# Self attention's sum of probabilities carried through all key tiles, and three blocks of work at new places in a hand-written order

## The chip, the cores and the metric

The kernel runs on one core of a Trainium2 chip. The metric is the device time of one execution in microseconds (us). The core's engines have their own instruction streams and meet only through semaphores: TensorE (PE; its weight loads are PEld), VectorE (DVE), ScalarE (ACT), GpSimd (POOL) and the queues that issue transfers (SPq, ACTq).

## The reference, cut to what matters

One decoder layer on x of 8 batches x 512 tokens x 512 features, 16 heads of 32:

```python
x = x + attn(layernorm(x), Wv, bv, Wo, bo)        # q = k = v = layernorm(x) @ Wv.T + bv
x = x + xattn(ctx, layernorm(x), b, seq_len)      # keys, values = halves of ctx; masked beyond seq_len
x = x + ffn(layernorm(x), w_gate, w_up, w_down)   # (silu(x @ wg.T) * (x @ wu.T)) @ wd.T, hidden 1536
# in both attentions, per head: softmax(q @ k.T / sqrt(32)) @ v over 512 keys
```

A softmax needs, per query, the sum of its exponentials over the 512 keys, the denominator.

## The kernel before

**Tiling.** Tokens are four tiles of 128 (`T`), features four of 128 (`KD`), heads four groups of four (`G`, `HG`). `probs` holds the exponentials of one group: four key tiles `kt` x four heads x 512 queries, keys on the partitions, in float32. So the sum over keys goes across partitions. GpSimd adds pairs of key tiles into one (two instructions of 128x1024 a pair, L1028), and TensorE multiplies the sum with `ones` (L658), four matmuls of 32 output rows and 512 columns at a time.

**Slots.** Everything runs in one order, written by `layout()` (L110) and walked by each engine for its own steps. It counts slots. A batch has 166: self attention (SA) 0 to 63, a middle part 64 to 101, cross attention (CA) 102 to 165 (called ca 0 to 63). Within a slot the kinds come in the order maxima, probs, AFTER, OTHER, FFN. A slot has

- one "maxima" step: a score matmul (L609), which VectorE reduces to the negated row maximum (L934), through two buffers, so that the matmul of one slot needs the reduction of two slots before; SA's run 28 slots ahead of its probs, thus from ca 36 to SA slot 35, CA's from slot 70 on;
- in SA and CA one "probs" step: the score matmul again (L625) and its exponential on ScalarE (L785), also through two buffers;
- every fourth slot "values" (L637, L643): exponentials times values for one key tile. For group g with first slot `at` = 16g they stand at at+5, +9, +13, +17 for kt 0 to 3.

**Denominators.** After the values of kt 1 and kt 3 GpSimd adds: kt 0 into 1 (at+9), kt 2 into 3 (at+17). Two products follow, `denom` half 0 at at+19 and half 1 at at+22 (L132), summed in PSUM. `den_copy` (L809) brings them to SBUF.

**Behind a group of SA.** VectorE takes reciprocals (`divide`, at+24, +25, L940), GpSimd multiplies (L1036, at+25), `fold` (at+27) splits the product in two float16 parts, the high one on ScalarE (L814), the low one on GpSimd (L1040). The output projection `out_proj` (at+31 to +34, L686) waits for the low part, then `out_add`, and the second layer norm (`stats`, `rstd` on GpSimd, `scale` L902, `norm` transposes L570, `norm_lo` L910).

**Other streams.** The feed forward of batch b-1 (`ffn_pieces`, 65 pieces a batch: 48 of gate or up L703, 16 of down L720, one of norm transposes) is dealt out, one piece a slot, from SA slot 19 of batch b; slots with `out_proj`, `proj` or `norm` are skipped (L200). The first layer norm of batch b+1 has its statistics at ca 0 and 1, its scaling at ca 3 to 8, its transposes at ca 6 to 10, and the projection `proj` (L582) at ca 9 to 24; from ca 28 the transfers fill the stacks from which SA's score matmuls read (`stack_proj`). The third layer norm's statistics stand at SA slot 12 of the next batch, behind `back_add` (L1048, GpSimd, slot 11), which completes CA's output; its scaling at slots 15 and 16.

**Banks.** Everything but scores and values shares three PSUM banks (`work`, L358), given out in the order of the steps.

## Time and profile before

| | us |
|---|---|
| median of 3 runs | 1987.17 (1986.63 to 1987.86) |
| the profiled execution | 1985.78 |
| its span, first to last instruction | 1984.0 |
| mean granted TensorE clock | 0.953 of full |

| engine | busy us | share of the span |
|---|---|---|
| PE | 1756.2 | 89% |
| DVE | 1251.6 | 63% |
| ACT | 907.3 | 46% |
| POOL | 938.5 | 47% |

The span holds eight batches. From the second on they repeat: SA's first slot of batch 3 starts at 742.0 us and that of batch 4 at 976.1 us, so a batch takes 234.1 us. Batch 0 has no feed forward beside it, and the last feed forward runs alone at the end. A matmul's recorded time is longer than its spacing, as matmuls are pipelined: costs are read from start to start. All times inside a batch are those of batch 3.

### The profile page before, as it was taken

The numbers are of one execution on the slowest core, as the hardware profiler recorded it, in microseconds if no ns is written. First come the engines' busy times: TensorE is split into PE (matmuls) and PEld (weight loads), VectorE is DVE, ScalarE is ACT, GpSimd is POOL, SyncE is SP. The second block draws the span as 40 slices with busy tenths as digits, with TensorE's granted clock in tenths as the row PEclk, the third lists the DMA queues.
The fourth block names the chain that finished last, engine by engine and source line by source line (L and its number), as shares of the span: only waits on it lengthen the run. The fifth ranks groups of instructions, "written<-read, shape, count | busy, mean of one in ns | idle before, by whom it ended". The sixth has DMA issues, their size and how long they took to land.

```text
span 1984.0 us, 34665 instructions
## 1 busy us (share of the span) xinstructions
PE 1756.2 (89%) x13632; PEld 873.2 (44%) x13632; DVE 1251.6 (63%) x2155; ACT 907.3 (46%) x1807; POOL 938.5 (47%) x714
## 2 busy tenths in 40 slices
PE   3876989999899998999989998999989999899869
PEld 2232326553355424553355533655345542555246
DVE  4746666486666766577664866658665776747433
ACT  1362555435553455524644255533555345542632
POOL 1152456534574256633655246642556426653632
PEclk9786999999999999999989999999989999999979
DMA  4543132112311033110421123110340104111000
GB/s 133 122 131 103 24 89 55 46 27 46 84 48 44 20 51 103 30 45 12 91 76 45 28 33 94 49 45 20 49 105 23 46 18 84 57 40 28 6 1 22
DMA packets 109396, 107.86 MB, mean 54 GB/s; under 512 B 38297, under 2 KB 87833, under 8 KB 108209
## 3 DMA queue, kind: packets, MB, share of 16 engines
q1 hardware_dynamic: 107186, 105.37, 21.8%
q8 instruction: 109, 1.79, 0.4%
q10 hardware_dynamic: 2048, 0.27, 0.1%
q14 instruction: 53, 0.43, 0.1%
HBM read 46.58 MB, written 8.41 MB: 28 GB/s over the span
## 4 chain that ended last, share of the span: by engine, by line
PE 59%; DVE 18%; POOL 10%; issue 4%; ACT 3%; DMA 3%; SPq 2%; POOLq 0%; ACTq 0%; DVEq 0%
PE work L703 10%; PE score_a L609 9%; POOL probs L1028 8%; DVE negmax L934 8%; PE work L720 8%; PE score_b L625 6%; PE attn L643 5%; PE attn L637 5%; PE work L658 5%; PE work L686 4%; PE work L582 4%; DVE bst L886 2%; DVE den L940 2%; DMA q_stack<-pqT 2%; PE work L570 2%
## 5 line engine op out<-in xcount | busy, mean ns | idle before, releaser
L934 DVE TENSOR_REDUCE negmax<-score_a 128x1 f32<-128x512 f32 x1024 | 674.2, 683 | 279.3 <-PE score_a L609 275.0
L1028 POOL TENSOR_TENSOR probs<-probs 128x1024 f32<-128x1024 f32 x256 | 599.3, 2363 | 529.7 <-PE attn L637 303.2
L785 ACT ACTIVATE probs<-score_b 128x512 f32<-128x512 f32 x1024 | 594.1, 597 | 551.7 <-PE score_b L625 545.7
L609 PE MATMUL score_a<-k_stack,q_stack 99*128 99x512 f16 (+1 forms) x1024 | 412.6, 404 | 121.7 <-DVE negmax L934 88.2
L625 PE MATMUL score_b<-q_stack,k_stack 100*128 100x512 f16 (+1 forms) x1024 | 398.8, 391 | 28.2 <-ACT probs L785 25.3
L609 PEld LDWEIGHTS score_a<-k_stack,q_stack 99*128 99x128 f16 (+1 forms) x1024 | 100.6, 98 | 381.8 <-DVE negmax L934 263.7
L1054 POOL TENSOR_TENSOR hid<-hraw,hid 128x256 f16<-128x256 f32 x192 | 135.1, 704 | 281.1 <-ACT hid L830 281.1
L703 PE MATMUL work<-x3T,wg 128*128 128x256 f16 x1536 | 204.0, 277 | 5.5 <-DVE x3T L910 5.5
L703 PE MATMUL work<-x3T,wu 128*128 128x256 f16 x1536 | 205.1, 277 | 0.0
L720 PE MATMUL work<-wd,hid 128*128 128x512 f16 x768 | 180.9, 379 | 0.5 <-DVE hraw L980 0.5
L703 PEld LDWEIGHTS work<-x3T,wu 128*128 128x128 f16 x1536 | 149.1, 99 | 61.8 <-issue 27.0
L703 PEld LDWEIGHTS work<-x3T,wg 128*128 128x128 f16 x1536 | 148.2, 99 | 63.4 <-issue 27.2
L976 DVE SCALAR_TENSOR_TENSOR th<-th,work 128x256 f32<-128x256 f32 x192 | 78.7, 410 | 137.7 <-ACT th L825 137.4
L830 ACT ACTIVATE hid<-hraw 128x256 f16<-128x256 f32 x192 | 79.6, 415 | 153.6 <-DVE hraw L980 153.6
L643 PE MATMUL attn<-probs,v_self 128*32 128x128 f32 x4096 | 149.8, 290 | 0.0
L658 PE MATMUL work<-probs,ones 128*32 128x512 f32 x1024 | 137.5, 609 | 11.5 <-POOL probs L1028 11.5
L625 PEld LDWEIGHTS score_b<-q_stack,k_stack 100*128 100x128 f16 (+1 forms) x1024 | 100.9, 99 | 103.0 <-ACT probs L785 45.7
L643 PEld LDWEIGHTS attn<-probs,v_self 128*32 128x32 f32 x4096 | 116.0, 141 | 53.5 <-issue 41.0
L637 PE MATMUL attn<-probs,v_ctx 128*32 128x512 f32 x1024 | 138.1, 612 | 1.0 <-ACT probs L785 1.0
L940 DVE RECIPROCAL den<-den 128x128 f32<-128x128 f32 x128 | 112.3, 919 | 35.0 <-ACT den L809 35.0
L720 PEld LDWEIGHTS work<-wd,hid 128*128 128x128 f16 x768 | 72.6, 98 | 92.8 <-issue 9.5
L582 PE MATMUL work<-wv,actT 128*128 128x512 f16 x384 | 103.9, 385 | 3.7 <-issue 3.7
(73 smaller groups left out, 1433.9 us busy)
## 6 DMA issues: line engine op xcount, KB each, us to landing
k_stack<-pqT SPq DMA_DIRECT2D x192, 128.0 KB
q_stack<-pqT SPq DMA_DIRECT2D x96, 128.0 KB
xin<-in_x SPq DMA_DIRECT2D x32, 256.0 KB, 5.1
res<-in_x SPq DMA_DIRECT2D x8, 1024.0 KB, 5.2
v_ctx<-in_ctx SPq DMA_DIRECT2D x8, 1024.0 KB, 6.2
keyT<-in_ctx_kT SPq DMA_DIRECT2D x32, 256.0 KB, 3.3
out<-res SPq DMA_DIRECT2D x32, 256.0 KB, 2.0
q_stack<-actT SPq DMA_DIRECT2D x96, 64.0 KB
```

Of the source, the lines that this page charges most:

```text
L582: last = nc.tensor.matmul(bank_of(key), actT[:, a, k, P * t:P * (t + 1)], wv[:, c, k, :], start=k == 0 and n == 0, stop=k == KD - 1 and n ...
L609: nc.tensor.matmul(score_a[:, n % 2, :], q_stack[0:K_MAX[x_], g, j, P * t:P * (t + 1)], k_stack[0:K_MAX[x_], g, j, :], start=True, stop=Tr ...
L625: nc.tensor.matmul(score_b[:, n % 2, :], k_stack[0:rows, g, j, P * kt:P * (kt + 1)], q_stack[0:rows, g, j, :], start=True, stop=True).then ...
L637: last = nc.tensor.matmul(attn[DH * j:DH * (j + 1), :], head_values(x_, kt, g, j), probs[:, kt, j, :], start=kt == 0, stop=kt == T - 1)
L643: last = nc.tensor.matmul(attn[DH * i:DH * (i + 1), P * j:P * (j + 1)], head_values(x_, kt, g, j), probs[:, kt, j, P * i:P * (i + 1)], sta ...
L658: last = nc.tensor.matmul(bank_of(key)[DH * i:DH * (i + 1), :], ones[:], summed, start=half == 0, stop=half == 1)
L703: last = nc.tensor.matmul(bank_of(key)[:, HALF * half:HALF * (half + 1)], wt[:, k, P * m:P * (m + 1)], x3T[:, a, k, :], start=k == 0 and a ...
L720: last = nc.tensor.matmul(bank_of(key), hid[:, a, m, P * tt:P * (tt + 1)], wd[:, m, :], start=m == 0 and a == 0, stop=m == MH - 1 and a == 1)
L785: nc.scalar.activation(probs[:, kt, j, :], score_b[:, n % 2, :], ACT.Exp, scale=(1.0 / (SP_ * SP_ * DH ** 0.5), 1.0 / CA_SCORE)[x_]).then_ ...
L934: nc.vector.tensor_reduce(negmax[:, g % 2, T * j + t:T * j + t + 1], score_a[:, n % 2, :], AX_X, ALU.max, negate=True).then_inc(max_done, 1)
L940: nc.vector.reciprocal(den[:, P * q:P * (q + 1)], den[:, P * q:P * (q + 1)]).then_inc(inverted, 1)
L1028: nc.gpsimd.tensor_tensor(probs[:, kt, j:j + 2], probs[:, kt - 1, j:j + 2], probs[:, kt, j:j + 2], ALU.add).then_inc(sums, 1)
```

## The change

- In SA the sum is carried: GpSimd adds kt 0 into 1 (at+9), 1 into 2 (at+13), 2 into 3 (at+17), six instructions in place of four, and one `denom` product (at+22) is left. `divide` moves to at+26, +27, `fold` to at+29, `out_proj` to at+33 to +36 for groups 0 and 1 and to at+33 and +34, two parts a slot, for groups 2 and 3. ScalarE's waits before it overwrites `probs` follow.
- The first layer norm writes its result over `xin`; its statistics and scaling move into the middle part (slots 66 to 84), its transposes to ca 10 to 13, `proj` to ca 14 to 29, `stack_proj` to ca 33 on. The load of the next x into `xin` moves from SA slot 30 to 5.
- The feed forward skips slots with `values` too.
- SA's maxima run 22 slots ahead in place of 28: from ca 42 to SA slot 41. CA's stay.
- The third layer norm's statistics start at SA slot 13, in two halves.

```diff
@@ -45,10 +45,12 @@
 PERIOD = 2 * PHASE + MID
-LEAD = 28
+LEAD = {SA: 22, CA: 28}
...
 LAG = 2
-NORM2 = 40
+LATE = 4
+OUT_AT = 33
+PROJ_AT = 14
@@ -82,10 +84,18 @@
     if x == SA:
-        return sa_slot(b, i - LEAD)
-    if i >= LEAD:
-        return ca_slot(b, i - LEAD)
-    return mid_slot(b, MID - PHASE // 2 + i)
+        return sa_slot(b, i - LEAD[SA])
+    return ca_slot(b, i - LEAD[CA] - (LATE if i < LEAD[CA] else 0))
+def out_slot(g, k):
+    return OUT_AT + (k if g < 2 else k // 2)
+def norm2_slot(g):
+    return out_slot(g, KD - 1) + 6
@@ -129,20 +139,22 @@
                 put(at + 18, AFTER, ("evacuate", b, x, g))
-                put(at + 19, AFTER, ("denom", b, x, g, 0))
+                if x == CA:
+                    put(at + 19, AFTER, ("denom", b, x, g, 0))
...
                     for q in range(T):
-                        put(at + 24 + q // 2, OTHER, ("divide", b, g, q))
-                    put(at + 27, OTHER, ("fold", b, g))
+                        put(at + 26 + q // 2, OTHER, ("divide", b, g, q))
+                    put(at + 29, OTHER, ("fold", b, g))
                     for k in range(KD):
-                        put(at + 31 + k, OTHER, ("out_proj", b, g, k))
-                    put(at + 35, OTHER, ("out_add", b, g))
-                    put(at + 36, OTHER, ("stats", 2, b, g), ("rstd", 2, b, (g,)))
-                    put(at + 38, OTHER, ("scale", 2, b, g))
-                    put(at + NORM2, OTHER, ("norm", 2, b, g))
-                    put(at + NORM2 + 1, OTHER, ("norm_lo", 2, b, g))
+                        put(at + out_slot(g, k), OTHER, ("out_proj", b, g, k))
+                    done = at + out_slot(g, KD - 1) + 1
+                    put(done, OTHER, ("out_add", b, g))
+                    put(done + 1, OTHER, ("stats", 2, b, g), ("rstd", 2, b, (g,)))
+                    put(done + 3, OTHER, ("scale", 2, b, g))
+                    put(at + norm2_slot(g), OTHER, ("norm", 2, b, g))
+                    put(at + norm2_slot(g) + 1, OTHER, ("norm_lo", 2, b, g))
@@ -150,45 +162,46 @@
             put(sa_slot(b, 3), OTHER, ("load_v", b))
-            put(sa_slot(b, 11), OTHER, ("load_x", b))
+            put(sa_slot(b, 12), OTHER, ("load_x", b))
...
         if b + 1 < B:
-            put(sa_slot(b, 30), OTHER, ("load_ordered", b + 1))
+            put(sa_slot(b, 5), OTHER, ("load_ordered", b + 1))
...
             for g in range(G):
-                at = sa_slot(b, max(UNITS * tile + NORM2 + 2, UNITS * (g + 1) + 1))
+                at = sa_slot(b, max(UNITS * tile + norm2_slot(tile) + 2, UNITS * (g + 1) + 1))
...
             for t in range(T):
-                put(ca_slot(b, t // 2), OTHER, ("stats", 1, b + 1, t))
-            put(ca_slot(b, 1), OTHER, ("rstd", 1, b + 1, (0, 1, 2, 3)))
+                put(mid_slot(b, 2 + 2 * t), OTHER, ("stats", 1, b + 1, t))
+            put(mid_slot(b, 9), OTHER, ("rstd", 1, b + 1, (0, 1, 2, 3)))
             for t in range(T):
-                put(ca_slot(b, (3, 4, 7, 8)[t]), OTHER, ("scale", 1, b + 1, t))
-                put(ca_slot(b, (6, 7, 9, 10)[t]), OTHER, ("norm", 1, b + 1, t))
-                put(ca_slot(b, (7, 8, 10, 11)[t]), OTHER, ("norm_lo", 1, b + 1, t))
-                at = ca_slot(b, 9 + KD * t)
+                put(mid_slot(b, 11 + 3 * t), OTHER, ("scale", 1, b + 1, t))
+                put(ca_slot(b, 10 + t), OTHER, ("norm", 1, b + 1, t))
+                put(ca_slot(b, 11 + t), OTHER, ("norm_lo", 1, b + 1, t))
+                at = ca_slot(b, PROJ_AT + KD * t)
...
                 put(at + KD + 1, OTHER, ("proj_t", b + 1, t))
-                put(at + KD + 2, OTHER, ("proj_lo", b + 1, t))
+                put(at + KD + 2, UNIT, ("proj_lo", b + 1, t))
             for g in range(G):
-                put(max(ca_slot(b, 28), ca_slot(b, UNITS * (g + 1) + 1)), AFTER, ("stack_proj", b + 1, g))
-        at = ca_slot(b, UNITS * 3 + 28)
-        for t in range(T):
-            put(at + t // 2, OTHER, ("stats", 3, b, t))
-        put(at + 1, OTHER, ("rstd", 3, b, (0, 1, 2, 3)))
+                at = max(PROJ_AT + KD * T + 3, UNITS * (g + 1) + 1)
+                put(ca_slot(b, at), AFTER, ("stack_proj", b + 1, g))
+        at = ca_slot(b, UNITS * 3 + 29)
+        for half in (0, 1):
+            put(at + 2 * half, OTHER, ("stats", 3, b, 2 * half), ("stats", 3, b, 2 * half + 1),
+                ("rstd", 3, b, (2 * half, 2 * half + 1)))
         for t in (0, 1):
-            put(at + 3 + t, OTHER, ("scale", 3, b, t))
-            put(at + 5 + t, OTHER, ("norm", 3, b, t))
-            put(at + 6 + t, OTHER, ("norm_lo", 3, b, t))
+            put(at + 2 + t, OTHER, ("scale", 3, b, t))
+            put(at + 4 + t, OTHER, ("norm", 3, b, t))
+            put(at + 5 + t, OTHER, ("norm_lo", 3, b, t))
@@ -197,7 +210,7 @@
         for piece in ffn_pieces(b):
-            while any(s[0] in ("out_proj", "proj", "norm") for s in slots.get(slot, ([],) * 5)[OTHER]):
+            while any(s[0] in ("out_proj", "proj", "norm", "values") for kind in slots.get(slot, ()) for s in kind):
@@ -220,12 +233,30 @@
+ADDS = {SA: 2 * (T - 1), CA: T}
+FIRST_SUM = {SA: 1, CA: 0}
+def adds_before(u):
+    b, r = divmod(u, 2 * G)
+    return G * (ADDS[SA] + ADDS[CA]) * b + (ADDS[SA] * r if r < G else ADDS[SA] * G + ADDS[CA] * (r - G))
+def denoms_before(u):
+    b, r = divmod(u, 2 * G)
+    return 3 * G * b + (r if r < G else G + 2 * (r - G))
...
         return step
-    if kind in ("proj", "out_proj", "gate_up", "denom") and step[-1] == 0:
+    if kind in ("proj", "out_proj", "gate_up") and step[-1] == 0:
+        return step[:-1]
+    if kind == "denom" and step[-1] == FIRST_SUM[step[2]]:
@@ -435,7 +466,13 @@
-            return 3 * (T * b + tile + 1) if ln == 2 else 2 * (b + 1)
+            if ln == 2:
+                return 3 * (T * b + tile + 1)
+            return 2 * (2 * b + tile // 2 + 1) if ln == 3 else 2 * (b + 1)
+        def normalized(ln, t):
+            return xin[:, t, :] if ln == 1 else xn[:, t % 2 + 2 * (ln == 3), :]
@@ -493,7 +530,7 @@
                     b = step[1]
-                    sp.wait_ge(normed[1], T * b)
+                    sp.wait_ge(norm_t[1], T * b)
@@ -568,7 +605,7 @@
                         last = nc.tensor.transpose(bank[:, P * k:P * (k + 1)],
-                                                   xn[:, t % 2 + 2 * (ln == 3), P * k:P * (k + 1)], ident[:])
+                                                   normalized(ln, t)[:, P * k:P * (k + 1)], ident[:])
@@ -649,14 +686,14 @@
                     key = step[:4]
-                    if half == 0:
+                    if half == FIRST_SUM[x_]:
                         claim(key)
-                    pe.wait_ge(sums, 4 * use(b, x_, g) + 2 + 2 * half)
+                    pe.wait_ge(sums, adds_before(use(b, x_, g)) + (ADDS[x_] if half else 2))
...
                         last = nc.tensor.matmul(bank_of(key)[DH * i:DH * (i + 1), :], ones[:], summed,
-                                                start=half == 0, stop=half == 1)
+                                                start=half == FIRST_SUM[x_], stop=half == 1)
@@ -772,15 +809,22 @@
                     _, b, x_, i = step
-                    kt, j = i % UNITS // HG, i % HG
+                    g, kt, j = i // UNITS, i % UNITS // HG, i % HG
...
-                    if kt % 2 == 0 and j % 2 == 0:
-                        need(act, sums, 4 * (u - 1) + kt + j // 2 + 1)
-                    elif kt % 2 and j == 0:
-                        need(act, denom_done, 2 * (u - 1) + 1 + kt // 2)
+                    if u > 0 and x_ == (CA if g == 0 else SA):
+                        if kt < T - 1 and j % 2 == 0:
+                            act.wait_ge(sums, adds_before(u - 1) + 2 * kt + j // 2 + 1)
+                        elif kt == T - 1 and j == 0:
+                            act.wait_ge(denom_done, denoms_before(u))
+                    elif u > 0:
+                        if kt % 2 == 0 and j % 2 == 0:
+                            act.wait_ge(sums, adds_before(u - 1) + kt + j // 2 + 1)
+                        elif kt % 2 and j == 0:
+                            act.wait_ge(denom_done, denoms_before(u - 1) + 1 + kt // 2)
@@ -802,7 +846,7 @@
                     key = ("denom", b, x_, g)
-                    act.wait_ge(denom_done, 2 * (use(b, x_, g) + 1))
+                    act.wait_ge(denom_done, denoms_before(use(b, x_, g) + 1))
@@ -892,9 +936,9 @@
                     dve.wait_ge(rstd[ln], rstd_count(ln, b, t))
-                    if t >= 2:
+                    if ln != 1 and t >= 2:
                         dve.wait_ge(norm_t[ln], T * b + t - 1)
-                    src, dst = (xin, res1, res2)[ln - 1][:, t, :], xn[:, t % 2 + 2 * (ln == 3), :]
+                    src, dst = (xin, res1, res2)[ln - 1][:, t, :], normalized(ln, t)
@@ -1021,10 +1065,12 @@
                     nc.gpsimd.tensor_tensor(res1[:, t, :], res1[:, t, :], bob[:], ALU.add).then_inc(bo_added, 1)
-                elif kind == "values" and step[4] % 2:
+                elif kind == "values" and (step[4] % 2 or step[2] == SA and step[4] > 0):
...
                     for j in (0, 2):
+                        if x_ == SA and kt > 1:
+                            pool.wait_ge(sums, adds_before(use(b, x_, g)) + 2 * (kt - 2) + j // 2 + 1)
...
                 elif kind == "divide" and step[3] == T - 1:

```

## Rows read from the trace of the kernel before

**Rows 1.** The page, its first section: busy us (share of the span) and instructions.

```profile
PE 1756.2 (89%) x13632; PEld 873.2 (44%) x13632; DVE 1251.6 (63%) x2155; ACT 907.3 (46%) x1807; POOL 938.5 (47%) x714
```

**Rows 2.** Stretches: us, busy PE, PEld, DVE, ACT, POOL; clock, DMA share, GB/s.

```profile
742.00:848.20 106.20, 95.71 (x964) 53.54 (x965) 62.23 (x107) 55.36 (x114) 63.50 (x48) 0.97 0.26 70
757.20:764.40 7.20, 2.15 (x6) 0.30 (x5) 5.26 (x13) 1.76 (x4) 3.10 (x4) 0.81 0.44 146
865.00:871.00 6.00, 5.97 (x26) 3.80 (x27) 4.04 (x8) 2.01 (x5) 3.89 (x5) 0.51 0.22 49
854.80:897.70 42.90, 39.57 (x255) 25.03 (x253) 34.01 (x62) 10.80 (x28) 12.06 (x19) 0.92 0.11 26
898.20:915.20 17.00, 15.07 (x83) 6.55 (x82) 16.69 (x29) 9.29 (x18) 6.06 (x4) 1.00 0.04 16
```

**Rows 3.** Timeline of PE, SA slots 26 to 29: start us, us, what [idle before].

```profile
783.72 0.38 PE L609 MATMUL score_a<-k_stack,q_stack 96*128 96x512 f16 x1
785.03 0.38 PE L609 MATMUL score_a<-k_stack,q_stack 96*128 96x512 f16 x1
787.42 0.39 PE L609 MATMUL score_a<-k_stack,q_stack 96*128 96x512 f16 x1 [0.91 <-DVE negmax L934]
...
789.27 1.11 PE L643 MATMUL attn<-probs,v_self 128*32 128x128 f32 x32
```

**Rows 4.** Timeline of PE, slots 46 to 59: one row of each kind.

```profile
817.72 0.39 PE L625 MATMUL score_b<-q_stack,k_stack 97*128 97x512 f16 x1 [1.49 <-ACT probs L785]
...
818.82 0.38 PE L625 MATMUL score_b<-q_stack,k_stack 97*128 97x512 f16 x1
...
823.98 1.07 PE L658 MATMUL work<-probs,ones 128*32 128x512 f32 x8
824.98 1.05 PE L703 MATMUL work<-x3T,wu 128*128 128x256 f16 x8
...
826.08 0.60 PE L570 MATMUL work<-ident,xn 128*128 128x128 f32 x4
828.18 0.66 PE L570 MATMUL work<-ident,xn 128*128 128x128 f32 x4 [1.49 <-DVE hraw L980]
...
839.00 1.46 PE L720 MATMUL work<-wd,hid 128*128 128x512 f16 x6
```

**Rows 5.** Timeline of POOL, slots 25 to 30.

```profile
783.02 4.67 POOL L1028 TENSOR_TENSOR probs<-probs 128x1024 f32<-128x1024 f32 x2 [0.26 <-PE attn L643]
787.64 1.27 POOL L1036 TENSOR_TENSOR attn_div<-attn_raw,den 128x512 f32<-128x512 f32 x1
788.87 0.68 POOL L1054 TENSOR_TENSOR hid<-hraw,hid 128x256 f16<-128x256 f32 x1
789.66 1.17 POOL L1040 TENSOR_TENSOR actT<-attn_div,actT 128x512 f16<-128x512 f32 x1
790.78 1.27 POOL L1023 TENSOR_TENSOR res<-res,bob 128x512 f32<-128x512 f32 x1
```

**Rows 6.** Timeline of ACT, slot 45: the fold of group 1.

```profile
816.25 0.63 ACT L814 ACTIVATE actT<-attn_div 128x512 f16<-128x512 f32 x1 [3.58 <-POOL attn_div L1036]
```

**Rows 7.** Timeline of POOL, slots 9 to 14.

```profile
753.17 4.68 POOL L1028 TENSOR_TENSOR probs<-probs 128x1024 f32<-128x1024 f32 x2 [4.13 <-PE attn L643]
757.81 1.27 POOL L1048 TENSOR_TENSOR res<-res,attn_div 128x512 f32<-128x512 f32 x1
```

**Rows 8.** Timeline of DVE, slots 13 to 17.

```profile
759.11 1.29 DVE L886 BATCH_NORM_STATS2 bst<-res 128x6 f32<-128x512 f32 x2 [2.45 <-POOL res L1048]
...
764.28 0.54 DVE L902 TENSOR_SCALAR xn<-res,mv,rs 128x512 f32<-128x512 f32 x1
```

**Rows 9.** Timeline of PE, slot 15 of SA, and ca 36.

```profile
761.04 0.39 PE L609 MATMUL score_a<-k_stack,q_stack 96*128 96x512 f16 x1 [3.33 <-DVE negmax L934]
...
948.49 0.39 PE L609 MATMUL score_a<-k_stack,q_stack 96*128 96x512 f16 x1 [1.68 <-DMA q_stack<-pqT]
```

**Rows 10.** Timeline of DVE, ca 9: a scaling while POOL adds.

```profile
909.94 2.38 DVE L902 TENSOR_SCALAR xn<-xin,mv,rs 128x512 f32<-128x512 f32 x1
```

## The prediction, written before the kernel after had run

> **What bounds the kernel now.** I read the page's first section, then busy time by stretch of one repeated batch, then the timelines where TensorE stands still. TensorE is busy for 89% of the span, VectorE for 63%, ScalarE and GpSimd for some 46% [rows 1]. In batch 3 the stretch from slot 0 to 64 takes 106.2 us with TensorE busy 95.7, and GpSimd is already busy 63.5 of them [rows 2]. So TensorE paces, and what it loses lies in a few places. In the middle part, 854.8 to 897.7, VectorE is busy 34.0 of 42.9 us by records that overlap their own gaps, and from 898.2 to 915.2, where the first layer norm stands, 16.7 of 17.0 [rows 2]: there VectorE is the pace. Two places cost twice. From 757.2 to 764.4 TensorE works 2.15 of 7.2 us, and the clock is down to a mean of 0.81; from 865.0 to 871.0, behind another idle piece, the clock is 0.51, thus 1.2 GHz in place of 2.4, and 6 us of work pass at half speed, some 3 us lost [rows 2].
>
> **The one product less.** A product of sums takes 1.00 us start to start, 823.98 to 824.98 [rows 4]. Four groups a batch: -4.0 us. It stands where TensorE is full, so I take it whole; were it covered by a VectorE stall, it would be worth nothing, so 0 to -4.
>
> **What GpSimd gets.** Two more additions a group. Two of them take 4.67 us, 4.62 until the next step starts [rows 5], so 4 x 4.62 = 18.5 us a batch. GpSimd has the room on average (63.5 of 106.2), but its queue is in order, and the place matters. The new pair for kt 2 of the next group stands at that group's slot +13 of kind AFTER; the low half of `fold` of the present group is moved to at+29, the same slot, of kind OTHER. So the fold, for which `out_proj` waits, now stands behind the additions. Before, it stood ahead of them, at +11.
>
> I count both queues from the end of the values of kt 1 (slot +9 of the next group). GpSimd: 0.2 until the first addition starts, 4.62 for the pair, 0.6 for a `hidden` step that falls here (0.68 recorded, and records overlap the next start a little), 1.2 for the multiplication of group g, 4.62 for the pair of kt 2, 1.15 for the low fold [rows 5]: 12.4 us. For group 0 the bias addition of slot 28 (1.2) and one more `hidden` (0.6) lie between: 14.2 us.
>
> TensorE until it stands before `out_proj`: a slot with maximum, probs and a gate piece takes 1.31 us (783.72 to 785.03 [rows 3]), without the maximum 1.10 (817.72 to 818.82 [rows 4]), with values and no feed forward 0.53 + 1.05 = 1.6, or 1.4 without the maximum [rows 3], a norm slot 0.96 (a transposed tile is 0.60 and more [rows 4]), a down slot 0.22 + 1.3 = 1.5 (six matmuls, recorded as 1.46 [rows 4]).
> - Group 0, slots 26 to 33: six gate slots 7.9, two values slots 3.2, and 0.5 that VectorE holds it up (four reciprocals and three maxima; 0.91 before [rows 3]): 11.5. It waits 2.7.
> - Group 1, slots 42 to 49: norm 0.96, five gate slots 5.4, two values slots 2.8: 9.1. It waits 3.3, a part of it earlier, at a probs matmul: ScalarE's high fold waits for the same multiplication (3.58 before [rows 6]) with the exponentials behind it.
> - Group 2, slots 58 to 65: norm slots 0.96 + 1.4, two gate 2.2, two down 3.0, values 2.8: 10.4. It waits 2.0.
> - Group 3: no additions follow, the middle part begins. Nothing.
> Sum 8.0, and 0.4 for the product of group 1, which now reaches its sum late: +8.4 us a batch. Bounds: 2 (if TensorE arrives 2 us later at each, as VectorE's queue could make it) and 14 (each wait 2 us longer, if `hidden` steps slip in front).
>
> **What goes away.** The two stalls of 1.49, at slot 46 behind the fold and at slot 52 where the transposes lack a bank [rows 4]: the fold's is inside the new waits now, and the transposes move behind an empty slot. With 0.4 of the 0.91 [rows 3] that is -3.4. The transfer for SA's stacks, late by 1.68 at ca 36 [rows 9], gets nine slots for eight: -1.7. Bounds for both together: 0 and -6.
>
> **Slots 9 to 19.** Additions end at 757.8, `back_add` at 759.1 [rows 7], VectorE's statistics wait 2.45 for it with the maxima behind, and TensorE stands 3.33 [rows 8, 9]. Afterwards the statistics come one slot later and in halves, but the pair of kt 2 (slot 13) follows `back_add` at once: 759.1 + 4.6 = 763.7, and only then GpSimd makes the first rstd, until 764.7, where before it was done ahead of the scaling at 764.28 [rows 8]. The stall keeps its shape; I count the first gate piece 1.1 us earlier. Bounds: -3 and +2 (x and the next x are now loaded in the same slots as the keys).
>
> **The first layer norm and the spread feed forward.** The move takes 4 statistics and 4 scalings, some 4 x 0.6 + 4 x 0.54 + 0.3 = 4.9 us of VectorE [rows 8], out of the stretch at 898.2 and puts it into that at 854.8 [rows 2]. In turn seven down pieces of the feed forward now remain behind slot 102, where two did, and those want TensorE, not VectorE. I count -1.5 in CA, whose maxima also begin six slots later, and +0.5 in the middle. The same maxima (6 x 0.22 us) are added in SA and change nothing in the sum. Bounds: -5 and +5, the whole 4.9 either way. Loads and their waits on SP only start earlier; `load_ordered` no longer waits.
>
> One rule bears on the scalings. Before, one beside GpSimd's additions took 2.38 us, another alone 0.54 [rows 8, 10]. The Trainium skill, "SBUF — State Buffer", section "Who interferes with whom", states that a VectorE instruction in a two-port mode and a GpSimd instruction exclude each other for a whole instruction. By that rule, the trace agrees, 64 more additions make more such meetings in SA, and the first layer norm's four scalings, now at slots 75 to 84, escape them. It is a rival below.
>
> **The clock.** New idle pieces of 2 to 3 us can bring the lower clock; the 5 us idle in 757.2 to 764.4 did, 1.49 alone at slots 46 and 52 did not [rows 2, 4]. I count one such fall a batch with some 4 us of work in it: +2. Bounds: 0 and +9 (three falls of 6 us, 3 us each).
>
> **The sum**, a steady batch: -4.0 + 8.4 - 3.4 - 1.7 - 1.1 - 1.5 + 0.5 + 2.0 = -0.8 us. Seven such: -6. Batch 0 has no feed forward; there the product's gain and the longer queue cancel: 0. The last feed forward alone is unchanged. The profiled execution took 1985.8 (span 1984.0), 1.4 below the median of 1987.2; a difference carries over, so 1987.2 - 6 = 1981 us.
>
> **The rivals.**
> 1. The new waits are mostly hidden: TensorE comes later to `out_proj`, for VectorE holds it in slots 26 to 33 (0.91 seen [rows 3]), and the three waits come to 5 us in place of 8.4, with no fall of the clock. -0.8 - 3.4 - 2.0 = -6.2 a batch: -43, 1944 us. For it: the slots really ran slower than my bare counts. Against: GpSimd's chain is plain addition.
> 2. Slower: the clock. TensorE's clock falls at group 0 and group 1, each time with 6 us of work at 0.51 as at 865.0 [rows 2], 3 us each plus one us for what then arrives late: 7 - 2.0 = +5 more, so +4 a batch, +29: 2016 us. It decides from more than one such fall a batch. For it: idle pieces of 3 us; against: dense work follows at once.
> 3. VectorE in the middle: all of the 4.9 us lands on its path, nothing comes back in CA: +4.4 + 1.5 - 0.8 = +5 a batch: 2023.
> 4. The port: two of the SA scalings a batch meet additions and take 1.8 us longer, and half is on the path: +1.8 - 0.8 = +1: 1994.
>
> **How the numbers follow.** Chances: my forecast 0.42, rival 1 0.22, rival 2 0.17, rival 3 0.08, rival 4 0.06, other things 0.05. What this kernel's measurement can tell from no change is about 0.2%, 4 us. My forecast's own range is 1965 to 1997; of its 0.42, 0.24 lies below 1983, 0.10 within and 0.08 above. With rival 1 faster is 0.47; with rivals 2, 3 and half of 4 slower is 0.39; the rest is 0.14. The range takes in rival 1 and rival 2 to its middle: 1945 to 2020.
>
> **What would show it.** After: additions x320 in place of x256, records of products (two an instruction) x768 in place of x1024. TensorE waiting for the low fold, L686 idle before <-POOL actT, some 6 us a batch, the rest of the 8.4 at ScalarE's exponentials, about 45 in all: right; under 30: rival 1. A mean clock under 0.945: rival 2. More wait of the score matmul for VectorE's maxima in the middle part: rival 3. Scalings of the second norm over 1.2 us in the mean: rival 4. I am wrong altogether if slots 25 to 66 don't get GpSimd nearly full.

## The result, and the profile after

| us | before | after |
|---|---|---|
| median | 1987.51 | 2022.72 (2021.51 to 2025.09, 4 runs) |
| ratio, 95% interval | | 1.0176 [1.0159, 1.0194] |
| span of the profiled execution | 1984.0 | 2020.6 |
| mean granted clock | 0.953 | 0.940 |

The kernel became 35 us slower. The prediction was 6 us faster, and 2022.7 lies outside its range (1945 to 2020). The page of after, its first section and the line by engine of the chain that ended last:

```profile
PE 1746.4 (86%) x13376; PEld 881.0 (44%) x13376; DVE 1265.5 (63%) x2155; ACT 907.9 (45%) x1807; POOL 1097.1 (54%) x794
...
PE 51%; POOL 20%; DVE 15%; issue 8%; ACT 3%; DMA 2%; SPq 1%; POOLq 0%; DVEq 0%; ACTq 0%
```

Beside [rows 1]: TensorE has 256 matmul records (two an instruction, so 128 matmuls) and 10 us less, GpSimd 80 instructions and 158.6 us more. The work removed and added is what the change says; TensorE's share of the span falls from 89% to 86%, so the time is in its waiting, and in its clock (0.953 to 0.940).

Stretches of before: batch 3 from SA slot 0 to CA's last, then its slots 12 to 24 (us, busy PE, PEld, DVE, ACT, POOL; clock, DMA share, GB/s):

```profile
742.00:976.10 234.10, 215.22 (x1705) 108.87 (x1705) 155.62 (x269) 110.57 (x226) 117.35 (x89) 0.97 0.21 51
754.80:780.00 25.20, 19.33 (x187) 10.63 (x186) 15.97 (x30) 11.13 (x22) 13.49 (x10) 0.86 0.23 70
```

The same of after, then its slots 32 to 52, then the stretch at half clock inside slots 16 to 24:

```profile
754.20:993.40 239.20, 213.75 (x1672) 109.57 (x1673) 157.23 (x269) 110.53 (x226) 137.06 (x99) 0.96 0.22 50
766.90:793.60 26.70, 20.10 (x169) 10.82 (x168) 18.21 (x30) 11.02 (x22) 19.30 (x14) 0.74 0.28 81
805.70:838.70 33.00, 27.18 (x297) 16.48 (x297) 19.68 (x31) 17.18 (x37) 29.14 (x21) 1.00 0.15 34
774.80:788.50 13.70, 10.95 (x65) 6.18 (x64) 8.58 (x13) 4.07 (x7) 10.53 (x9) 0.50 0.25 70
```

**Where a batch's time is.** To compare all kernels I split the mean period of batches 2 to 6 of each trace in three: the time in which no matmul record runs (idle); half of the time that matmuls run while the granted clock is 0.50, 1.2 GHz in place of 2.4 (what the low clock costs); and the rest, the work at full clock.

| kernel | median us | ratio to before | period | work | idle | low clock |
|---|---|---|---|---|---|---|
| before | 1987.5 | 1 | 234.0 | 209.7 | 18.9 | 5.4 |
| after | 2022.7 | 1.0176 | 238.9 | 205.5 | 25.7 | 7.8 |
| e1 moves only | 1972.0 | 0.9925 [0.991, 0.994] | 232.5 | 209.7 | 18.9 | 4.0 |
| e2 sum only | 1977.5 | 0.996 [0.9946, 0.9973] | 231.6 | 205.7 | 21.9 | 4.0 |
| e3 after, fold one slot earlier | 2071.3 | 1.0427 [1.0411, 1.0442] | 245.9 | 205.3 | 27.3 | 13.3 |
| e7 e3, filled | 2057.1 | 1.0352 [1.0336, 1.0367] | 243.3 | 208.9 | 24.5 | 10.0 |
| e14 after, low fold alone earlier | 2036.5 | 1.0252 [1.0212, 1.0291] | 241.5 | 205.2 | 26.3 | 10.0 |
| e4 after, old fold places | 2044.4 | 1.0288 [1.027, 1.0305] | 242.3 | 205.7 | 27.8 | 8.9 |
| e5 e1, old fold places | 2016.5 | 1.0147 [1.013, 1.0163] | 239.0 | 209.7 | 23.0 | 6.3 |
| e6 e1, old feed forward rule | 1957.2 | 0.9847 [0.9832, 0.9862] | 230.4 | 210.2 | 15.7 | 4.5 |
| e8 after, old feed forward rule | 2011.6 | 1.011 [1.0093, 1.0127] | 237.2 | 206.4 | 23.0 | 7.8 |
| e10 e6, old fold places | 1995.0 | 1.0032 [1.0021, 1.0043] | 235.6 | 210.7 | 20.1 | 4.8 |
| e9 e8, rstd first | 1986.1 | 0.9984 [0.9973, 0.9995] | 233.8 | 206.5 | 21.7 | 5.6 |
| e13 after, scalings together | 1999.9 | 1.0066 [1.0041, 1.0092] | 236.2 | 205.5 | 24.5 | 6.3 |
| e11 e6, `back_add` first | 1948.7 | 0.9803 [0.9786, 0.9819] | 229.4 | 210.6 | 15.8 | 2.9 |
| e12 e9, `back_add` first | 1993.1 | 1.0029 [1.0018, 1.004] | 234.4 | 206.5 | 21.4 | 6.6 |

Waits that are given below by slot, and idle times of a stretch of slots, are means of batches 2 to 6 too; rows are those of batch 3.

After against before, a batch: -4.2 work, +6.8 idle, +2.4 low clock, +5.0 in all, 35 us over seven batches. The prediction had -4.0, +1.2 and +2.0.

Groups of after: line engine op, out<-in, count | busy us, mean ns | idle before it, what ended it.

```profile
L1074 POOL TENSOR_TENSOR probs<-probs 128x1024 f32<-128x1024 f32 x320 | 755.7, 2382 | 491.4 <-PE attn L674 359.8
...
L723 PE MATMUL work<-wo,actT 128*128 128x512 f16 x384 | 104.5, 400 | 24.9 <-POOL actT L1086 24.8
L757 PE MATMUL work<-wd,hid 128*128 128x512 f16 x768 | 191.1, 394 | 22.0 <-DVE hraw L1024 22.0
L695 PE MATMUL work<-probs,ones 128*32 128x512 f32 x768 | 103.1, 609 | 18.9 <-POOL probs L1074 18.9
L946 DVE TENSOR_SCALAR xn<-res,mv,rs 128x512 f32<-128x512 f32 x64 | 61.5, 973 | 9.0 <-POOL rs L1056 7.8 <-POOL rs L1061 1.2
```

Two of these waits are new: 24.8 us of the output projection for the low fold, which was forecast, and 22.0 of the down projection, which was not. GpSimd's queue in slots 11 to 15, then in slots 41 to 49 (start us, us, what [idle before]):

```profile
765.20 4.68 POOL L1074 TENSOR_TENSOR probs<-probs 128x1024 f32<-128x1024 f32 x2 [4.03 <-PE attn L680]
769.84 1.27 POOL L1094 TENSOR_TENSOR res<-res,attn_div 128x512 f32<-128x512 f32 x1
771.06 5.11 POOL L1074 TENSOR_TENSOR probs<-probs 128x1024 f32<-128x1024 f32 x2
776.13 0.19 POOL L1054 TENSOR_TENSOR rs<-mv,powers 128x2 f32<-128x2 f32 x1
776.40 0.71 POOL L1056 TENSOR_TENSOR rs<-rs,powers 128x2 f32<-128x2 f32 x1
...
778.22 4.83 POOL L1074 TENSOR_TENSOR probs<-probs 128x1024 f32<-128x1024 f32 x2
...
823.69 4.68 POOL L1074 TENSOR_TENSOR probs<-probs 128x1024 f32<-128x1024 f32 x2 [0.27 <-PE attn L680]
828.34 0.66 POOL L1100 TENSOR_TENSOR hid<-hraw,hid 128x256 f16<-128x256 f32 x1
829.17 1.27 POOL L1082 TENSOR_TENSOR attn_div<-attn_raw,den 128x512 f32<-128x512 f32 x1 [0.17 <-DVE den L984]
830.39 4.68 POOL L1074 TENSOR_TENSOR probs<-probs 128x1024 f32<-128x1024 f32 x2
835.03 1.15 POOL L1086 TENSOR_TENSOR actT<-attn_div,actT 128x512 f16<-128x512 f32 x1
```

From 823.69 to the low fold's end at 836.2 it is the chain that the prediction counted for group 1: 12.5 us, where it had 12.4. VectorE over the first of the two places, and one row of ScalarE, the fold of group 2:

```profile
771.14 1.28 DVE L930 BATCH_NORM_STATS2 bst<-res 128x6 f32<-128x512 f32 x2 [1.74 <-POOL res L1094]
...
777.14 0.55 DVE L946 TENSOR_SCALAR xn<-res,mv,rs 128x512 f32<-128x512 f32 x1 [1.11 <-POOL rs L1056]
778.21 2.64 DVE L946 TENSOR_SCALAR xn<-res,mv,rs 128x512 f32<-128x512 f32 x1
...
853.91 0.63 ACT L858 ACTIVATE actT<-attn_div 128x512 f16<-128x512 f32 x1 [3.01 <-POOL attn_div L1082]
```

TensorE, where it waited in these places:

```profile
773.34 0.39 PE L646 MATMUL score_a<-k_stack,q_stack 96*128 96x512 f16 x1 [3.05 <-DVE negmax L978]
...
780.99 1.09 PE L607 MATMUL work<-ident,xn 128*128 128x128 f32 x4 [1.21 <-DVE xn L946]
...
783.98 1.86 PE L740 MATMUL work<-x3T,wg 128*128 128x256 f16 x8 [1.05 <-DVE x3T L954]
...
832.00 0.38 PE L662 MATMUL score_b<-q_stack,k_stack 97*128 97x512 f16 x1 [0.95 <-ACT probs L829]
...
836.33 0.38 PE L723 MATMUL work<-wo,actT 128*128 128x512 f16 x1 [1.63 <-POOL actT L1086]
...
855.77 4.39 PE L757 MATMUL work<-wd,hid 128*128 128x512 f16 x12 [3.06 <-DVE hraw L1024]
```

The second scaling begins with the additions of kt 3 (778.21 and 778.22) and takes 2.64 us; its neighbour took 0.55. The transposes wait 1.21 for it, and the clock stands at 0.50 from 774.8 to 788.5.

### The profile page after: what moved, and what is told of

Read it like the earlier page. It is cut to its first block, busy times and chain, and to the rows that moved or that the text cites. A ratio compares the mean times of both kernels' runs of the same rounds, so it can differ in the third digit from the quotient of the medians.

```text
span 2020.6 us, 34313 instructions
## 1 busy us (share of the span) xinstructions
PE 1746.4 (86%) x13376; PEld 881.0 (44%) x13376; DVE 1265.5 (63%) x2155; ACT 907.9 (45%) x1807; POOL 1097.1 (54%) x794
## 4 chain that ended last, share of the span: by engine, by line
PE 51%; POOL 20%; DVE 15%; issue 8%; ACT 3%; DMA 2%; SPq 1%; POOLq 0%; DVEq 0%; ACTq 0%
POOL probs L1074 15%; PE work L757 8%; PE score_a L646 8%; DVE negmax L978 7%; PE work L740 6%; PE score_b L662 6%; PE attn L674 6%; PE work L619 4%; PE work L723 4%; PE work L695 3%; PE attn L680 3%; DVE xn L946 1%; POOL hid L1100 1%; POOL attn_div L1082 1%; DVE den L984 1%
## 5 line engine op out<-in xcount | busy, mean ns | idle before, releaser
L1074 POOL TENSOR_TENSOR probs<-probs 128x1024 f32<-128x1024 f32 x320 | 755.7, 2382 | 491.4 <-PE attn L674 359.8
L978 DVE TENSOR_REDUCE negmax<-score_a 128x1 f32<-128x512 f32 x1024 | 681.7, 685 | 390.1 <-PE score_a L646 384.8
L740 PE MATMUL work<-x3T,wg 128*128 128x256 f16 x1536 | 209.2, 281 | 10.6 <-DVE x3T L954 10.6
L757 PE MATMUL work<-wd,hid 128*128 128x512 f16 x768 | 191.1, 394 | 22.0 <-DVE hraw L1024 22.0
L740 PE MATMUL work<-x3T,wu 128*128 128x256 f16 x1536 | 206.4, 279 | 0.0
L740 PEld LDWEIGHTS work<-x3T,wg 128*128 128x128 f16 x1536 | 152.7, 100 | 64.4 <-issue 23.0
L723 PE MATMUL work<-wo,actT 128*128 128x512 f16 x384 | 104.5, 400 | 24.9 <-POOL actT L1086 24.8
L695 PE MATMUL work<-probs,ones 128*32 128x512 f32 x768 | 103.1, 609 | 18.9 <-POOL probs L1074 18.9
```

Source lines behind the costliest of these rows:

```text
L695: last = nc.tensor.matmul(bank_of(key)[DH * i:DH * (i + 1), :], ones[:], summed, start=half == FIRST_SUM[x_], stop=half == 1)
L723: last = nc.tensor.matmul(bank_of(key), actT[:, a, k, P * t:P * (t + 1)], wo[:, c, k, :], start=k == 0 and n == 0, stop=k == KD - 1 and n ...
L740: last = nc.tensor.matmul(bank_of(key)[:, HALF * half:HALF * (half + 1)], wt[:, k, P * m:P * (m + 1)], x3T[:, a, k, :], start=k == 0 and a ...
L757: last = nc.tensor.matmul(bank_of(key), hid[:, a, m, P * tt:P * (tt + 1)], wd[:, m, :], start=m == 0 and a == 0, stop=m == MH - 1 and a == 1)
L978: nc.vector.tensor_reduce(negmax[:, g % 2, T * j + t:T * j + t + 1], score_a[:, n % 2, :], AX_X, ALU.max, negate=True).then_inc(max_done, 1)
L1074: nc.gpsimd.tensor_tensor(probs[:, kt, j:j + 2], probs[:, kt - 1, j:j + 2], probs[:, kt, j:j + 2], ALU.add).then_inc(sums, 1)
```

## The experiments

**The two halves of the change.** e1 is after with the carried sum undone, e2 is before with the carried sum alone.

```diff
 e1
-                if x == CA:
-                    put(at + 19, AFTER, ("denom", b, x, g, 0))
+                put(at + 19, AFTER, ("denom", b, x, g, 0))
...
-ADDS = {SA: 2 * (T - 1), CA: T}
+ADDS = {SA: T, CA: T}
```

> The kernel after with only the carried sum undone: four additions a group and two products in self attention again, all slots as in the kernel after (divide at at+26, fold at at+29, out_proj from at+33). Queue theory (the loss is GpSimd's in-order queue, which now holds the additions of kt 2 ahead of the low fold, of the third norm's rstd and of the hidden steps): faster than after by more than the product costs; the waits of TensorE at slots 33, 49 and 64 (8.2 us a batch) and the longer low clock in slots 16 to 24 go, four products of 1.0 us come back, so 1970 to 1990 us. Rival theory (the loss comes from the moved work: first layer norm in the middle part, feed forward pieces behind slot 102): the period stays near 239 us, 4 us more for the products, so 2020 to 2050 us.

> The kernel before with only the carried sum put in: six additions and one product a group of self attention, every other step in its old slot (fold at at+27, two slots ahead of the new additions). Queue theory: the low fold is not behind the additions here, so out_proj waits little (under 2 us a batch), but the third norm's rstd at slots 13 to 15, the hidden steps and the sums for the one product stand behind them: 1990 to 2010 us. Rival theory (moves): the sum costs nothing and the product's 4 us a batch come off: 1955 to 1970 us.

Each half alone makes the kernel faster, by 0.75% and 0.4%; together they are 1.76% slower. So neither is the loss: it is an interaction. On the old places the sum gives 9 us (1987 to 1977.5), on the new ones it costs 51 (1972 to 2022.7). By the table, from e1 to after: -4.2 work, +6.8 idle, +3.8 low clock.

The traces say where the two halves meet. The sum shortens the batch of before by 2.4 us (to e2) and lengthens that of e1 by 6.4 (to after), 8.8 apart. In slots 12 to 24 it adds 0.5 to before and 4.3 to e1; from slot 24 to the last exponential of self attention, slot 63, it takes 2.0 from before and adds 2.3 to e1. So 3.8 and 4.3 of the 8.8 us lie in these two stretches. Slots 12 to 24 of e1, and the row of TensorE where its down projection waits:

```profile
748.30:770.80 22.50, 18.71 (x177) 10.18 (x176) 16.20 (x30) 10.85 (x22) 14.50 (x12) 0.85 0.35 101
```

```profile
830.69 5.30 PE L756 MATMUL work<-wd,hid 128*128 128x512 f16 x12 [3.07 <-DVE hraw L1023]
```

The stall of 3 us in front of the down projection is there without the sum too: it belongs to the moves. Slots 12 to 24 are 4.2 us shorter than in after.

**The fold's place.** e3 puts the whole fold one slot earlier, ahead of the additions; e7 is e3 with matmuls whose result is overwritten, ahead of the product, in groups 1 and 2; e14 moves the low fold alone.

```diff
 e3
-                    put(at + 29, OTHER, ("fold", b, g))
+                    put(at + 28, OTHER, ("fold", b, g))
 e7, before the product's wait for the sum, in groups 1 and 2 from batch 1 on
+                            for _f in range(8):
+                                nc.tensor.matmul(bank_of(key), actT[:, 0, 0, 0:P], wo[:, 0, 0, :], start=True, stop=True)
 e14, on GpSimd, before the additions of kt 2
+                    if x_ == SA and g > 0 and kt == 2:
+                        low_fold(b, g - 1)
```

> The kernel after with fold one slot earlier (at+28 for at+29), so that its low half stands ahead of the additions of kt 2 in GpSimd's queue; nothing else moves. Queue theory, by my count: the waits for the low fold at slots 33 and 49 (2.8 us a batch idle before L723, and the part at VectorE's and ScalarE's steps in front) go, 3 to 5 us a batch with the clock: 1985 to 2000 us. If TensorE only passes the wait on to the next step that needs GpSimd (the product at at+22 needs the additions of kt 3): 2010 to 2022 us, and the idle time stands before the product. Rival theory (moves): no change, 2018 to 2025 us.

> The kernel with the fold one slot earlier (2071 us, period 245.9 us, of which 30.7 us at the low clock) with eight extra float16 matmuls of 512 columns into the product's own bank, ahead of its wait for the sums, in groups 1 and 2 of batches 1 to 7: TensorE is busy in place of idle there, and the extra results are overwritten. Clock theory (TensorE idle for 1.6 and 2.2 us at slots 38 and 54 lowers the clock for what follows): low time falls from 30.7 us a batch to under 24, and although up to 16 x 0.22 = 3.5 us of work is added a batch, the time falls to 2040 to 2065 us. Rival (the low clock comes from other idle pieces, at slots 15 to 19 and 63): low time unchanged, 2070 to 2085 us.

> The kernel after, with one change on GpSimd alone: the low part of the fold of groups 0 to 2 is made directly ahead of the additions of kt 2 of the next group, in the same slot, and not behind them. ScalarE's high part stays. Theory place: the waits of the output projection for the low part (24.9 us in all, 1.18 at slot 33 and 1.64 at slot 49 in batch 3) are the queue's order; they go, and the additions end only 1.2 us later, which their product (slots 38, 54) has room for: -2 to -3 us a batch, ratio to before 1.005 to 1.012. Rival, capacity: GpSimd's queue is full in slots 25 to 66, and what the fold gains the product of the sum loses, as with the whole fold one slot earlier in the run before (1.0427 there, products waiting 1.6 to 2.2 at slots 38 and 54): waits of the product on GpSimd above 35 us in all (18.9 in after), ratio 1.018 or more. Second rival: GpSimd now waits for ScalarE's high part, which stands behind exponentials; then the additions start over 1 us later than with a full queue, and the ratio is 1.025 to 1.045.

The same two groups in e3, then in e14:

```profile
L695 PE MATMUL work<-probs,ones 128*32 128x512 f32 x768 | 103.2, 609 | 46.9 <-POOL probs L1074 46.8
L723 PE MATMUL work<-wo,actT 128*128 128x512 f16 x384 | 101.0, 390 | 0.0
```

```profile
L695 PE MATMUL work<-probs,ones 128*32 128x512 f32 x768 | 103.7, 611 | 54.7 <-POOL probs L1081 54.7
L723 PE MATMUL work<-wo,actT 128*128 128x512 f16 x384 | 102.2, 393 | 0.0
```

Both times the wait of the output projection is gone (24.8 to 0) and comes back, larger, at the product (18.9 to 46.8 and 54.7; in batch 3 of e14, 2.93 us at slot 54). Both kernels are slower, by 49 and 14 us. In these two the order of GpSimd's queue only changed who waits: from slot 24 to 63 TensorE idles 6.9 us in after, 7.1 in e14 and 10.1 in e3. Of the 2.6 us a batch that e14 is longer than after, 2.2 are low clock. In e14 GpSimd's own wait for ScalarE's high part was 0.74 us in batch 3, so the price of waiting for ScalarE was below what its second rival wanted, though the ratio, 1.0252, lies in that rival's range.

e7 tells idle time from its sequel. The filler adds 3.6 us of work a batch (205.3 to 208.9), stands where 2.8 of idle time stood, and 3.3 of low clock go, and the kernel is 14 us faster with more to do. A stretch of e3, then the clock of the whole e7 from the view of cores (e3's mean is 0.921):

```profile
820.60:867.50 46.90, 40.61 (x453) 25.31 (x457) 28.51 (x46) 24.80 (x52) 38.21 (x29) 0.96 0.10 24
```

```profile
core 0: 2053.1 us, clock 0.932
```

**The places of divide, fold and output projection.** e4 and e5 give after and e1 their old places (divide at+24, fold at+27, output projection from at+31, two parts a slot for groups 2 and 3 kept); e10 does it to e6.

```diff
-OUT_AT = 33
+OUT_AT = 31
```

> The kernel after with only the steps behind a group of self attention two slots earlier, as before: divide at at+24, fold at at+27 (ahead of the additions of kt 2 at at+29), out_proj from at+31. Theory A (what makes sum and moves worse together than alone is the place of the fold: behind the additions of kt 2): the waits for the low fold (2.8 us a batch) go and do not come back in full, period 231 to 235 us for 238.9, 1965 to 1990 us. Rival B (GpSimd's queue is simply full beside the spread feed forward, the place is indifferent, and the wait is passed on as in the kernel with the fold one slot earlier): 238 to 246 us a batch, 2015 to 2070 us.

> The same without the carried sum (four additions, two products a group), so all moves and the old places of divide, fold and out_proj. Theory A: between moves only (1972 us) and 10 us less, as the stall of 3.07 us at slot 64 (the first down piece has no bank until ScalarE is past the fold) comes out of step with the norm transposes: 1955 to 1972 us. Rival B: the places behind a group do nothing: 1968 to 1976 us.

> No carried sum, old feed forward rule, and divide, fold and out_proj in their old places; what is left of the change is the first layer norm, projection, leads and third norm. It splits the 30 us that the moves with the old feed forward rule gained (1957). If the later places behind a group are worth nothing without the skipping: 1952 to 1962 us. If they carry the gain, as 44 us did beside the skipping (2016 against 1972): 1975 to 2000 us.

The later places are worth 44 us without the sum (e5 against e1), 22 with it (e4 against after), and 38 under the old feed forward rule (e10 against e6). So giving the multiplication and the fold more slots is good in itself; the sum then takes half of it back. Read the other way, the sum costs 28 us on the old places (e5 to e4) and 51 on the new. From slot 24 to 63 it adds 4.3 us of idle time a batch on the new places (e1 to after; 4.2 from e6 to e8), 1.3 on the old ones (e5 to e4), and 0.1 in the old kernel (before to e2), where new waits of 1.1 and 0.5 came and one of 1.5 went. GpSimd has the same additions in each, so their amount alone does not set the loss: it matters which steps stand behind them.

**The rule of the feed forward.** e6 and e8 are e1 and after, with slots of `values` open to feed forward pieces again.

```diff
-            while any(s[0] in ("out_proj", "proj", "norm", "values") for kind in slots.get(slot, ()) for s in kind):
+            while any(s[0] in ("out_proj", "proj", "norm") for kind in slots.get(slot, ())[3:4] for s in kind):
```

> Moves only (no carried sum) with the feed forward's old rule: slots with values are no longer skipped. If the gain of moves only (15 us) lies in the spread feed forward: back to 1985 to 1995 us. If it lies in the first layer norm, the projection and the lead of the maxima: 1965 to 1975 us.

> The kernel after with one line undone: the feed forward skips only out_proj, proj and norm slots again, so pieces stand in the slots with values. Theory C (the spread feed forward is what makes the carried sum dear: without the skipping, TensorE has more work between the values of kt 1 and out_proj, and GpSimd's chain of 12 to 14 us is covered): the waits at slots 33, 49 and 64 shrink below 2 us a batch in all, 1950 to 1975 us. Rival D (the two costs simply add: the sum costs after minus moves only, 50 us, wherever the feed forward stands): 1957 + 50 = 2007 us, 1995 to 2015.

The spread feed forward costs 15 us without the sum and 11 with it. The down projection's wait at slot 64 (3.06) is gone in e6 and in e8; in e8 the output projection of group 2 waits 0.61 there for the low fold. The reading: its first piece has no bank until ScalarE has read one of the three, ScalarE stands at the fold (3.01 at 853.91), which waits for GpSimd's multiplication. With the old rule other pieces stand there. That order was seen in the trace, not tried by itself.

**Slots 11 to 16.** e9 is e8 with statistics and rstd of the third norm in the kind of the probs step (`UNIT`), ahead of the kind AFTER, so that rstd is made ahead of GpSimd's additions of kt 2; e13 is after with both scalings in slot 15; e11 and e12 are e6 and e9 with SA's first pair of additions behind the first rstd, so that `back_add` comes first.

```diff
 e9
-            put(at + 2 * half, OTHER, ("stats", 3, b, 2 * half), ("stats", 3, b, 2 * half + 1),
+            put(at + 2 * half, UNIT, ("stats", 3, b, 2 * half), ("stats", 3, b, 2 * half + 1),
 e13
-            put(at + 2 + t, OTHER, ("scale", 3, b, t))
+            put(at + 2, OTHER, ("scale", 3, b, t))
 e11 and e12, on GpSimd, behind the first rstd
+                    if ln == 3 and lo == 0 and b + 1 < B:
+                        add_pair(b + 1, SA, 0, 1)
```

> The same, and besides the third norm's statistics and rstd stand ahead of the values step in their slot (13 and 15), so GpSimd makes the first rstd before the additions of kt 2 instead of behind them. Queue theory for slots 16 to 20 (12.3 us in after, 9.2 to 9.3 where the rstd is not behind these additions): 2 to 4 us a batch come back, 15 to 30 us below the kernel with only the old feed forward rule. Rival (the stall there is VectorE's wait for back_add alone): within 5 us of it.

> The kernel after, with one change: both scalings of the third layer norm stand in slot 15 (after: 15 and 16), so the second follows the first at once on VectorE, 0.5 us earlier. In after GpSimd begins the pair of additions for kt 3 at 778.22 and the second scaling, begun at 778.21, takes 2.64 us where the first took 0.55. Theory port: the meeting itself is the cost. If the second scaling runs before those additions start, it takes about 0.55, the norm's transposes come about 2 us earlier, TensorE idles 1.2 us less in slots 16 to 19 and its clock falls for less time there (0.74 of full in slots 12 to 24 in after, 0.8 or more expected): -2 us a batch, 14 us in all, ratio to before 1.007 to 1.012. Rival, place: the late rstd (776.1 to 777.1, behind the additions of kt 2) is the cost, and the meeting adds little, since the first scaling is late anyway: less than 4 us changes, ratio 1.015 to 1.018. Second rival: the first scaling and the second meet the additions both, the mean goes up from 0.97 us, and the kernel is slower.

> No carried sum, the moves with the old feed forward rule (1957 us), and from batch 1 on GpSimd makes self attention's first pair of additions (group 0, kt 1) behind back_add and the third norm's first rstd instead of ahead of them. Queue theory (TensorE's 3.1 us stall at slot 16 is back_add standing behind 4.7 us of additions): back_add ends some 2 us earlier, the stall shrinks to under 1.5 us, the low clock of slots 16 to 20 may go, 2 to 5 us a batch: 1925 to 1945 us. Rival (the stall only passes on to the product that needs these additions, or to VectorE's own statistics): 1952 to 1965 us.

> The same order on GpSimd in the kernel with the carried sum, the moves, the old feed forward rule and the third rstd ahead of the additions (1986 us). Two pairs of additions now follow each other from 760 us on, and the low fold of later groups stays behind a pair. If the carried sum's cost was mainly the block at slots 12 to 20: within 10 us of the kernel above. If it is GpSimd's queue at the later groups (out_proj waits of 5 us a batch at slots 33, 49, 65): 20 to 35 us above it, 1955 to 1975 us.

Slots 12 to 24 of e8, and of e9; then e9's second scaling and its group of scalings:

```profile
763.80:791.80 28.00, 21.01 (x178) 11.28 (x177) 18.25 (x30) 10.97 (x22) 19.24 (x14) 0.76 0.29 77
```

```profile
757.30:780.70 23.40, 17.40 (x177) 10.05 (x176) 17.39 (x30) 10.74 (x22) 18.88 (x14) 0.93 0.32 92
```

```profile
767.23 1.98 DVE L946 TENSOR_SCALAR xn<-res,mv,rs 128x512 f32<-128x512 f32 x1
```

```profile
L946 DVE TENSOR_SCALAR xn<-res,mv,rs 128x512 f32<-128x512 f32 x64 | 65.2, 1031 | 10.3 <-POOL rs L1061 10.2
```

The same work, 4.6 us shorter. The kernel gains 25 us; the mean batch saves 1.3 of idle and 2.2 of low clock. The scalings of e9 meet additions even more (1031 ns in the mean, 973 in after), but earlier: behind the second one the transposes waited 0.35 us, where in e8 they waited 1.39. e13, slots 12 to 24; its scalings, two in one row, and the additions of kt 3 behind them; and the group of scalings:

```profile
762.70:785.60 22.90, 17.48 (x169) 9.53 (x168) 16.29 (x30) 10.82 (x22) 19.14 (x14) 0.85 0.32 95
```

```profile
772.96 1.00 DVE L946 TENSOR_SCALAR xn<-res,mv,rs 128x512 f32<-128x512 f32 x2 [1.11 <-POOL rs L1056]
774.03 4.65 POOL L1074 TENSOR_TENSOR probs<-probs 128x1024 f32<-128x1024 f32 x2
```

```profile
L946 DVE TENSOR_SCALAR xn<-res,mv,rs 128x512 f32<-128x512 f32 x64 | 46.7, 750 | 9.0 <-POOL rs L1056 7.8 <-POOL rs L1061 1.2
```

One step half a microsecond earlier, and 22 us of the kernel are back (1.0176 to 1.0066; the intervals are far apart). The late rstd stayed as it was, 1.11 of wait in both, so the rival that made it the whole cost falls. Outside slots 16 to 24 the trace keeps after's waits: the same 2.57 at slot 33, 1.64 at 49 and 3.07 at 64 (3.06). Both scalings together take 1.00 us in place of 3.19 (0.55 and 2.64), the transposes' wait of 1.21 is gone, and 1.5 of the 2.7 us a batch are the low clock.

e11 is the fastest kernel, 1948.7 us, 1.97% below before. Its slots 12 to 24:

```profile
741.40:763.60 22.20, 17.04 (x186) 9.39 (x185) 17.49 (x30) 10.93 (x22) 16.36 (x12) 1.00 0.37 99
```

In this batch the clock does not fall there at all, against 0.92 in e6; in the mean of the batches slots 12 to 24 lose 1.0 us to the low clock, 2.4 in e6. The stall at slot 16 is halved (1.52 for 3.06). The meeting is here too, a scaling of 1.97 us, and the transposes behind it wait:

```profile
752.24 0.63 PE L606 MATMUL work<-ident,xn 128*128 128x128 f32 x4 [1.37 <-DVE xn L945]
```

It gains 8.5 us on e6; with the sum the same order costs 7 (e12 against e9). Why is open: e12 and e9 differ only in GpSimd's order. In e12 the product at slot 22 waits 1.1 us for its additions, and the middle part loses 2.4 us to the low clock, 0.9 in e9; I did not take it apart.

**What the expectations missed.** The times of e2, e3, e5, e6, e11 and e12 lie outside every range written before them, and e13's ratio (1.0066) just below that of its theory (1.007 to 1.012). For e3 the idle time did move in front of the product, as one of its theories had it, but the time was 49 us beyond that range.

## Why the prediction was wrong

- **The product less** -4.0: right, -4.2 of work a batch.
- **GpSimd's queue**: right in its chain (12.4 us forecast, 12.5 seen) and in that the queue is nearly full where TensorE waits for it (29.14 of 33.0 us in slots 32 to 52; over slots 25 to 66, from 795.0 to 867.6, it is 61.9 of 72.6). The waits at group 0 came to 2.57 (1.39 at a maxima matmul and 1.18; 2.7 forecast), at group 1 to 1.64 (3.3 forecast; the 0.93 at the exponentials before it stands in e1 too, 0.94). Group 2's 2.0 did not show: TensorE already stands 3.06 at slot 64, inside the same time. With 0.28 at the product of slot 54 that makes 4.5, and 8.4 were forecast: right in kind, 3.9 too much.
- **What goes away** -3.4: failed. The stalls at slots 46 and 52, 2.98, went. Behind them came 3.06 at slot 64, 0.93 at 48 and 0.66 at 42. I wrote that the transposes "move behind an empty slot" and did not ask which piece now asks for a bank while ScalarE stands at the fold. e1 has the same 3.07, and e6, which lacks the spread feed forward, hasn't. So +1.7 in place of -3.4, 5.1 off.
- **Slots 9 to 19** -1.1: failed, and this is the dearest single place. Slots 12 to 24 were 1.5 us longer (25.2 to 26.7) although a product less stands in the kernel. I saw that rstd would come behind the additions and counted nothing for what follows; the -1.1 had no working behind it. TensorE's waits there add up to 6.3, 1.2 more than before (5.2), 2.3 off, and the low clock comes on top (3.1 us before, 5.5 after). The second scaling then meets the next pair of additions. Rival 4 had the mechanism, VectorE's scaling beside GpSimd's additions, but its sign watched the second norm, and it priced it at +1.8 a batch with a chance of 0.06; it came at the third norm, and taken away alone (e13) it is worth 2.7 us a batch, 1.5 of it the clock that falls behind it. Before, the scaling of 2.38 us [rows 10] cost little: the transposes behind it waited 0.61.

```profile
912.46 0.63 PE L570 MATMUL work<-ident,xn 128*128 128x128 f32 x4 [0.61 <-DVE xn L902]
```

- **CA** -1.5 and -1.7: failed. The transfer's 1.68 [rows 9] went, and so did the waits that the first layer norm made. In their place stand 1.23 at slot 122, 0.82 at 133, 0.86 at 140, 0.47 at 143: `proj` in its new slots waits for banks and, by my reading, crowds the denominators. Idle time in CA fell from 5.2 us to 4.7: -0.5 in place of -3.2, 2.7 off. e1 has the waits of 1.23, 0.82 and 0.86 as well; I did not try `proj` alone.
- **The middle** +0.5 and **the clock** +2.0: near, +0.4 (without the wait at slot 64) and +2.4. But the clock's loss was put at `out_proj`. There it was 1.00 (805.7 to 838.7); it fell in slots 16 to 24 and by 64 to 70.
- **Together**: -3.9 + 5.1 + 2.3 + 2.7 - 0.1 are 6.1 of idle time missed; by the table it is 5.6 (+6.8 against +1.2). The 0.5 between them are small differences of other waits. By stretch the idle time grew by 1.0 in slots 12 to 24, by 2.8 from there to slot 63 and by 3.5 from slot 63 to CA, and fell by 0.5 in CA.
- **The rivals.** The size was that of rivals 2 and 3 (2016, 2023) with neither mechanism in its place. The signs chosen beforehand could not tell them apart: 24.8 us before the output projection (under 30) spoke for rival 1, which had the kernel faster, a clock of 0.940 (under 0.945) for rival 2, and no scaling of the second norm took over 1.2 us, so that rival 4's sign was absent. The chances named for slower add up to 0.36 and those for faster to 0.46; 0.39 and 0.47 hold only with a part of the other things, which is not said. All my rivals were one term gone wrong, on a sum whose terms stood side by side. What decided was that the terms meet: e1 and e2 are both faster than before.

The runs account for the step from e1 to after thus: 22 of 51 us are the meeting at slots 15 and 16 (e13). The rest is what remains from e1 to e13, 232.5 to 236.2 us a batch: -4.2 work, +5.6 idle, +2.3 low clock. The waits for the fold at slots 33 and 49 (2.57 and 1.64) are most of that idle. They go with the places: 23 of the 51 us are what the sum takes back of the later places' gain (e5 to e4 against e1 to after). That these 23 and the 22 add up is an estimate, as no run has both; e4 still has the meeting, with the transposes waiting 1.21. No run removed the waits for the fold without making another wait on the same queue, so that they are a matter of the queue's capacity is shown in part only, by e3 and e14, and the 0.1 us of idle time that the sum adds there in the old kernel speaks against capacity alone.

## What to carry to other kernels

Work moved to an engine that is half idle on average still costs the pacing engine when it stands in an in-order queue with steps that the pacing engine waits for; where that queue is nearly full, reordering it may only rename the wait (e3, e14), while a step put half a microsecond earlier elsewhere gave back 22 us (e13). Test two edits apart before judging their sum: here -15 and -9 us made +35. And price a stall with its sequel: a wait of 1.2 us behind one of 3 cost as much again in TensorE's clock.
